# Issue order of the output products of the first mixer: bank by bank, first two terms ahead of the third

### What is the reference?

```python
# D = 512 features, here 1024 rows to a core
dt, v, gate = split(xc @ in_proj_w.T, 3)          # per feature tile of 128: three products
gate = sigmoid(gate)
final = chunk_out + carries * exp(L)              # scans over time, per feature tile
vm = einsum('bnhd,hm->bnmd', final, head_mix)     # mixing of heads
out = vm * gate @ out_proj_w.T                    # sum over all four feature tiles
return residual + out
```

### Which lines change?

The wait for all three banks' users is taken apart. The first two terms of tiles 0 and 1 are issued after the wait for `s_arg` alone, those of tiles 2 and 3 after `s_sig`, those of tiles 4 and 5 after `s_vb`. Then comes the wait for the third term's input and the third term of all six. Within a pair of tiles the two terms of one tile follow each other. The number of products, their operands, and all that comes from `mixed(n - 1)` on are unchanged.

```diff
                 n = KD * (b + 1)
                 pe.wait_ge(s_wo, 16)
-                pe.wait_ge(s_arg, n)
-                pe.wait_ge(s_sig, n)
-                pe.wait_ge(s_vb, 2 * n - 1)
-                for k in range(KD - 1):
-                    pe.wait_ge(s_gm, n - KD + k + 1)
-                    for i in range(EARLY):
-                        out_part(i, k)
+                pe.wait_ge(s_gm, n - KD + 2)
+                for free, tiles in (((s_arg, n), (0, 1)), ((s_sig, n), (2, 3)), ((s_vb, 2 * n - 1), (4, 5))):
+                    pe.wait_ge(*free)
+                    for i in tiles:
+                        for k in range(2):
+                            out_part(i, k)
+                pe.wait_ge(s_gm, n - 1)
+                for i in range(EARLY):
+                    out_part(i, 2)
                 mixed(n - 1)
                 pe.wait_ge(s_gm, n)
                 for i in range(EARLY):
```

### Where does the old version spend its time?

The page is one execution under the profiler, slowest core; times in us unless marked ns, Lnnn a source line. Parts: engine busy times, 40 slices in busy tenths (PEclk is TensorE's granted clock), DMA queues, the critical chain, the costliest instruction groups (busy, mean ns, idle before and its releaser), DMA issues. The chain is left out here.

```text
span 1346.5 us, 36016 instructions; the slowest of 8 cores (1335.6 to 1346.5 us)
## 1 busy us (share of the span) xinstructions
PE 1154.4 (86%) x15646; PEld 896.1 (67%) x15646; DVE 807.0 (60%) x1801; ACT 569.8 (42%) x1130; POOL 237.0 (18%) x122
## 2 busy tenths in 40 slices
PE   2999857999999848898899988999989998865786
PEld 2444346788888638787688775877768777552785
DVE  5597577464644464557676666666656676542564
ACT  2535144342422135435554346553455544423752
POOL 3213034140400050000400004000040000101641
PEclk8999879999999867789998999999989999977888
DMA  9500012010010030000100021000210002001520
GB/s 273 184 0 1 0 65 94 32 63 32 32 63 0 1 105 34 3 3 3 34 3 3 3 95 34 3 3 3 96 34 3 3 3 96 3 1 62 161 93 16
DMA packets 27693, 58.63 MB, mean 44 GB/s; under 512 B 2320, under 2 KB 7696, under 8 KB 26512
## 3 DMA queue, kind: packets, MB, share of 16 engines
q1 hardware_dynamic: 27536, 56.33, 12.9%
HBM read 55.80 MB, written 0.52 MB: 42 GB/s over the span
## 5 line engine op out<-in xcount | busy, mean ns | idle before, releaser
L954 PE MATMUL banks<-f_x_hi,f_w_hi 128*128 128x512 f32 (+1 forms) x384 | 141.5, 368 | 25.9 <-ACT f_silu L821 17.7
L2005 PE MATMUL banks<-b_x_hi,b_w_hi 128*128 128x256 f32 (+1 forms) x448 | 150.3, 336 | 5.6 <-ACT b_raw L1340 3.6
L1687 DVE SCALAR_TENSOR_TENSOR b_conv<-b_raw,b_taps,b_conv 128x256 f32<-128x256 f32 x312 | 136.0, 478 | 20.8 <-ACT b_conv L1347 18.0
L954 PE MATMUL banks<-f_x_lo,f_w_hi 128*128 128x512 f32 (+1 forms) x384 | 140.1, 365 | 0.0
L954 PE MATMUL banks<-f_x_hi,f_w_lo 128*128 128x512 f32 (+1 forms) x384 | 140.0, 365 | 0.0
L2005 PE MATMUL banks<-b_x_lo,b_w_hi 128*128 128x256 f32 (+1 forms) x448 | 129.1, 288 | 0.0
L2005 PE MATMUL banks<-b_x_hi,b_w_lo 128*128 128x256 f32 (+1 forms) x448 | 128.7, 287 | 0.0
L890 DVE TENSOR_TENSOR f_h<-banks,f_silu 128x512 f32<-128x512 f32 (+1 forms) x48 | 28.5, 600 | 131.0 <-PE banks L954 107.8
L768 POOL TENSOR_TENSOR f_w_lo<-stage,f_w_hi 128x2048 fp32r<-128x2048 f32 x15 | 78.4, 5231 | 144.0 <-ACT f_w_hi L792 144.0
L2005 PEld LDWEIGHTS banks<-b_x_hi,b_w_hi 128*128 128x128 f32 x448 | 89.4, 200 | 19.4 <-ACT b_raw L1340 8.4
L954 PEld LDWEIGHTS banks<-f_x_hi,f_w_hi 128*128 128x128 f32 x384 | 76.6, 200 | 38.6 <-ACT f_silu L821 18.7
(11 more groups left out here) (282 smaller groups left out, 2499.1 us busy)
## 6 DMA issues: line engine op xcount, KB each, us to landing
stage<-in_b_qkvz SPq DMA_DIRECT2D x8, 1024.0 KB, 9.2
stage<-in_ffn_gate SPq DMA_DIRECT2D x6, 1024.0 KB, 5.3
stage<-in_ffn_up SPq DMA_DIRECT2D x6, 1024.0 KB, 5.3
stage<-in_ffn_down SPq DMA_DIRECT2D x6, 1024.0 KB, 5.0
b_w_z<-in_b_qkvz SPq DMA_DIRECT2D x8, 512.0 KB, 5.1
b_o_cur<-in_b_out SPq DMA_DIRECT2D x4, 1024.0 KB, 7.3
a_w_in<-in_a_in SPq DMA_DIRECT2D x4, 768.0 KB, 14.7
a_gate<-in_x SPq DMA_DIRECT2D x2, 1024.0 KB, 9.5
```

Of the source, the lines that this page charges most:

```text
L954: mm = pe.matmul(bank, w[:, j % SLOTS, kind, cols], x[:, k, t, :], start=(k == 0 and i == 0), stop=(k == KD - 1 and i == 2))
L1687: dve.scalar_tensor_tensor(conv[:, i, b, :], raw[:, i, b, tap:tap + 2 * P], taps[:, HEADS * (q // PAIRS) + b, i, tap:tap + 1], conv[:, i, ...
L2005: mm = pe.matmul(flat(bank[i % 2])[:, 2 * P * b + new.start:2 * P * b + new.stop], wt[:, k, b, i * P:(i + 1) * P], xt[:, k, at + new.start ...
```

### How long did it take before?

| | before |
|---|---|
| median of 3 runs | 1351.7 us (1349.79 to 1354.95) |
| profiled execution, its own time | 1348.27 us |
| its span, slowest core (core 1) | 1346.5 us |
| spans of the cores | 1335.6 to 1346.5 us |
| PE busy | 1154.4 us (86%) |
| DVE busy | 807.0 us (60%) |
| ACT busy | 569.8 us (42%) |
| POOL busy | 237.0 us (18%) |
| L546, output products of the first mixer | 64 records, 30.1 us |

### What was expected?

TensorE was taken to set the pace where the change acts; 3.4 us from moved records plus 2.1 us from the clock make 5.5 us, from 1351.7 us to a forecast of 1346.4 us, range 1343 to 1350.5.

### Did it help?

Change in run time: -0.45%.

The changed kernel takes 1347.14 us (median). Its ratio to the kernel before is 0.9955, 95% interval [0.9939, 0.9971]; on 1351.7 us that is 6.1 us less (3.9 to 8.2). In the profiled execution of the changed kernel one die (cores 0 to 3) ran at a lower clock, so the cores of the other die are read here, and compared with the same cores of the kernel before.

A forecast was written before the change was run, and what follows sets the result against it.

The forecast's parts named there:

- The moved work, 3.4 us: Before the fourth mixing: eight records of row tiles 0 and 1 move into TensorE's idle stretch, gaining 3.4 us.
- What bounds the stretch: Third to fourth mixing: TensorE's queue, not the scans, delays the fourth mixing, by some 8.4 us.
- The clock is lost through the idle, 2.1 us: Products behind the sigmoid: the idle drops the clock to 0.50 for about 4.2 us of products, costing 2.1 us.
- I expect the clock to stay up: Behind the shortened idle before the sigmoid, 2.2 us long: the clock would not fall, saving 2.1 us.
- The layers behind "should only shift": Layers after this one: weights are staged early, so they should start sooner and otherwise stay the same.
- second term: Products behind the sigmoid: 2.1 us gained because the shorter idle keeps the clock up.
- The other outcome that had been weighed: 3.4 us gained here, but two or three further half-clock stretches of 2.1 us each in later layers; about 1353 us.

### Why was the prediction right in its size, and where it failed?

The main cause of the 6.1 us is that eight matmul records (the first two terms of two row tiles) left TensorE's queue between the last sigmoid and the mixing of the last tile's heads, and went into a stretch in which TensorE had idled for 6 us. From the third mixing to the fourth TensorE took 25.3 to 25.5 us before, and 21.4 us on three and 19.7 us on one of the four cores compared after. With only those products issued early and everything else left in the old order it was the same two values, and the kernel's ratio to the one before was 0.9973 [0.9950, 0.9995]; with the new order but nothing issued early it was 25.3 to 25.6 us and 1.0006 [0.9986, 1.0025]. The span, as a mean over all eight cores, fell by 5.1 us with the change (give or take 1.1), by 5.5 us (1.1) with the early issue alone and by 0.4 us (1.6) with the order alone.

**The moved work, 3.4 us: right.** With the clock at 1.00 throughout in both, the stretch was 23.16 us where extra products filled the idle and nothing was moved, and 19.73 us where the products were moved and the rest filled: 3.43 us for eight records of 0.43 us.

**What bounds the stretch: right.** The claim was that TensorE's queue, not the scans, sets the start of the fourth mixing. After the change it starts at 153.31 us, 4.4 us behind the end of the scans, so nothing of the gain met a new wait. One reading beside it was not right, and cost nothing: the idle was said to end with the last sigmoid and the gating behind it. That gating had begun before the sigmoid (138.43 against 138.56 us), and in the program only the third terms wait for it; with the change the first product behind the idle starts 0.06 us after the sigmoid.

**The clock is lost through the idle, 2.1 us: right.** Twelve records of work that is thrown away, put into the idle of the kernel before, kept the granted clock at 1.00 in this stretch on all eight cores and took 2.1 to 2.4 us out of it; the ratio was 0.9977 [0.9961, 0.9992].

**"I expect the clock to stay up": wrong on most cores.** The clock before had fallen some 3.4 us after TensorE's last product, and the step took an idle that ends after 2.3 us to be short enough. It stayed up on one of the four cores compared. On the other three the clock fell to 0.50 (1.2 GHz) all the same, about 1.2 us after the products had begun again, for some 3.4 us, which made the same 28 records take 13.98 instead of 12.28 us: 1.70 us of the 2.1 to 2.4 us were lost again. In the kernel with only the early issue it fell on five of eight cores. Wherever it fell, in all these kernels, it did so 3.1 to 3.8 us after the end of the last product ahead of the idle (worked out from the one-microsecond means), whether TensorE was still idle then or had been back at work for 0.8 to 1.2 us. So ending the idle sooner did not call off the fall on most cores. What spared the others is open. With the idle cut to 0.57 us by two more extra products, it fell on none. So the change gains 4.0 us on most cores and 5.7 us on the others, where 5.5 us had been forecast for all.

The Trainium skill, "TensorE: Matmul & The Clock Gate", Part 1, says that "the default state is throttled, and activity releases the throttle", and gives two levels, 1.2 and 2.4 GHz. The traces agree: filling the idle with useless products kept the clock at 1.00, and in this stretch, on the cores read here, a whole microsecond in one state was at 0.50 or 1.00. The same part calls the number of slow products variable from run to run of one kernel. The traces show the like between the cores of one execution: with the same idle of 2.29 us, one core had about 3.4 us of slow products and another none.

**The layers behind "should only shift": right for the next layer, not settled behind it.** From the start of the first feed-forward layer's statistics to the first projection of the delta mixer it is 342.2 to 342.3 us before and 342.3 to 342.6 us after, on the cores of the same die. From there on the cores differ by more than the whole gain, with and without the change. The rows of the feed-forward layers' first statistics follow, with the first and the last start as their last figures: first those of cores 5 and 7 before, then those of cores 5 and 7 after.

```profile
L853 DVE BATCH_NORM_STATS2 f_stats<-rows x10: 676/694/715, 174.6 to 1226.9; 128x6 f32<-128x512 f32 x10
L853 DVE BATCH_NORM_STATS2 f_stats<-rows x10: 662/676/694, 174.8 to 1234.0; 128x6 f32<-128x512 f32 x10
```

```profile
L855 DVE BATCH_NORM_STATS2 f_stats<-rows x10: 675/676/695, 170.9 to 1230.7; 128x6 f32<-128x512 f32 x10
L855 DVE BATCH_NORM_STATS2 f_stats<-rows x10: 675/694/709, 170.5 to 1223.5; 128x6 f32<-128x512 f32 x10
```

Before, that is 1052.3 and 1059.2 us; after, 1059.8 and 1053.0 us. On cores 4 and 6 it is 1055.9 and 1055.8 us before, 1056.4 and 1062.6 us after. With one execution of each and such a spread, an effect of a few microseconds on the later layers can be neither seen nor ruled out there. Over the many runs something does show: the mean granted clock of all eight cores rose from 0.9152 to 0.9199 (give or take 0.001), and stayed at 0.9155 with the new order alone. The half-clock time saved between the mixings, 3.4 or 6.8 us, makes only 0.0013 or 0.0025 of that (it is at half clock, in a span of some 1340 us). So elsewhere too the clock was up a little more, which "only shift" did not allow for. With the idle filled and nothing moved it was 0.9213, and there the mean span fell by 5.7 us (give or take 1.3) where the stretch gave 2.1 to 2.4. Where the clock was won, and why, no run here isolates.

The 6.1 us measured (3.9 to 8.2) hold 4.0 as well as 5.7 us; what lies between is not settled. That the forecast of 1346.4 us lay so near 1347.14 us therefore does not confirm its second term: that one was too large by some 1.5 us on most cores (0.6 us came of it there, not 2.1), and that the total came out all the same is in part luck.

The other outcome that had been weighed had two halves. The drop in this stretch did stay, on most cores. Further half-clock time in the later layers and a time near 1353 us did not come about: the mean clock rose.

### What carries over to other kernels?

When TensorE waits for the last of several things and then has a queue ahead of the product that the chain needs, count what in that queue could run before the wait: each record moved is worth its pitch (here eight times 0.43 us), as long as the next input is ready sooner than the queue ends. The idle has a second price, the clock of what comes after it; to take that back the idle has to shrink further than it did here (0.57 us left: no fall; 2.3 us left: a fall on most cores; nothing in between was tried). Where a gain is a few microseconds and the slowest of eight cores is timed, judge it by a stretch between two events on one core, which here repeated within 0.3 us wherever the clock did the same, and by the mean over the cores, not by the slowest core alone.

### What did the runs show of the hardware that was not expected?

- The clock can fall while TensorE is busy again: on core 5 of the changed kernel the products restarted at 139.49 us at a clock of 1.00, and it fell at about 140.7 us. In the kernel before it fell inside the idle. In both it fell 3.1 to 3.6 us after the last product ahead of the idle.
- The same idle of 2.3 us led to a fall on three of four cores of one execution, and on five of eight in the kernel with only the early issue. What decides between them was not tried.
- Twelve extra records on the engine that sets the pace made the kernel faster, ratio 0.9977 [0.9961, 0.9992]. The stretch behind them gave 2.1 to 2.4 us, and the mean span over the cores fell by 5.7 us, give or take 1.3; the difference is unexplained.
